# Eight tiles of the first layer turned by TensorE instead of by DMA, and the third weight loaded and split one layer later

### Which function is being tuned?

```python
h = relu(layernorm(x))
h = relu(gat(h, edges, W1, att_src1, att_dst1, b1))
x = x + gat(h, edges, W2, att_src2, att_dst2, b2)
h = relu(layernorm(x))
h = relu(gcn(h, W3, b3, edges))
return x + gcn(h, W4, b4, edges)
# gat: h = x @ W, softmax over each node's incoming edges, weighted sum of h[src]
# gcn: h = x @ W, scaled by degrees, summed over the incoming edges
# 2,500 edges and one self-loop for every node
```

### What was edited?

Eight tiles of layer 1, the numbers 48, 51, ... 69, are no longer crossed but turned by TensorE; they keep the early loading and the early turning time of crossed tiles. The wait of a DMA transpose for its buffer goes by the crossed tile six crossed tiles back and no longer by the tile six back. The third weight's load begins in window 111 (window 64 before), its reductions in window 114 (67), its maximum is taken in window 125 (78), and its splits run in windows 127 to 132 (122 to 127). The fourth weight's load moves from window 129 to 134, with its reductions.

```diff
-        self.crossed = layer == 1 and g >= FIRST_CROSSED or layer == 2 and g >= SECOND_CROSSED
-        self.turn_at = turn_at if turn_at is not None else g - 2 if self.crossed else g - 1
+        self.crossed = layer == 1 and g >= FIRST_CROSSED and g not in TURNED_BETWEEN or layer == 2 and g >= SECOND_CROSSED
+        self.early = layer == 1 and g >= FIRST_CROSSED or layer == 2 and g >= SECOND_CROSSED
+        self.turn_at = turn_at if turn_at is not None else g - 2 if self.early else g - 1
...
 FIRST_CROSSED = 6
+TURNED_BETWEEN = tuple(range(48, 70, 3))
...
-    W3_AT = SCATTERED - 2
...
+    crossed_tiles = [t for t in Q if t.crossed]
...
+    W3_AT = begin["2"] + 32
+    W3_SPLIT = begin["2"] + 48
...
-    W4_AT = begin["2"] + 50
+    W4_AT = W3_SPLIT + KC + 1
...
                 if t.xn >= KEEP:
-                    sp.wait_ge(h_ready, t.g - KEEP + 1)
+                    sp.wait_ge(h_ready, crossed_tiles[t.xn - KEEP].hr + 1)
...
                 for t in due(w + 3):
-                    if not t.by_pool and not t.crossed:
+                    if not t.by_pool and not t.early:
                         (load_x if t.layer == 1 else load)(t)
                 for t in due(w + 4):
-                    if t.crossed and t.layer == 1:
+                    if t.early and t.layer == 1:
                         load_x(t)
...
-                for layer, first in ((2, TURNED + 6), (3, begin["2"] + 43), (4, begin["3"])):
+                for layer, first in ((2, TURNED + 6), (3, W3_SPLIT), (4, begin["3"])):
...
             def all_max(layer):
                 pe.wait_ge(w_max, layer)
-                if layer == 3:
-                    pe.wait_ge(perm_ready, 1)
...
-                    if layer == 4:
+                    if layer > 2:
                         dve.wait_ge(e_stored, (ET + 1) * 16)
...
-                for layer, top_from, each, low_from in ((2, 22, 1, TURNED + 6), (3, W3_AT + 3, 2, begin["2"] + 43),
+                for layer, top_from, each, low_from in ((2, 22, 1, TURNED + 6), (3, W3_AT + 3, 2, W3_SPLIT),
...
                     if w == max_at[layer] + 1:
                         scale_w(layer)
+                        if layer == 3:
+                            grow3()
...
                 if w == begin["2"] + 4:
                     dinv_exact()
-                    grow3()
```

More of the change, by code:

```diff
@@ L261, in build @@
     max_at = {2: TURNED + 4, 3: W3_AT + 2 + 2 * KC, 4: begin["2m"] + 14}
-    W4_AT = begin["2"] + 50
+    W4_AT = W3_SPLIT + KC + 1
     assert W4_AT + 3 + 2 * KC <= max_at[4]
-    assert max_at[3] + 1 < EDGES[1]
+    assert W3_AT + 1 + 2 * KC > EDGES[1] + 2 * ET and max_at[3] + 1 < W3_SPLIT
     def gat_of(w):
```

### Where does the old version spend its time?

One profiled execution on the slowest core, in us unless ns is written; L12 is line 12 of the kernel. 1 busy time (PEld: TensorE's weight loads), 2 busy tenths in 40 slices (PEclk: granted clock), 3 DMA queues, 4 the chain that ended last, 5 costly groups with the idle time before them and its releaser, 6 DMA issues.

```text
span 2150.9 us, 34932 instructions
## 1 busy us (share of the span) xinstructions
PE 2097.0 (97%) x12917; PEld 1310.2 (61%) x12917; DVE 1409.9 (66%) x3210; ACT 918.8 (43%) x1289; POOL 906.6 (42%) x1106
## 2 busy tenths in 40 slices
PE   7999999899999999999999999999999999989997
PEld 4666665556666665666565666666666666656664
DVE  8989754334776779777877566456567447865552
ACT  4444454433454555444445444243344333333331
POOL 3221168614333321254544554443245622346662
PEclk9999999999999999999999999999999999999999
DMA  5988999995556549988887554466699636776552
GB/s 186 234 224 202 221 207 199 191 215 172 192 173 217 193 160 224 237 213 202 268 279 260 178 177 148 147 244 243 225 322 335 225 114 213 235 228 217 199 191 101
DMA packets 297487, 452.13 MB, mean 210 GB/s; under 512 B 193267, under 2 KB 193465, under 8 KB 297190
## 3 DMA queue, kind: packets, MB, share of 16 engines
q1 hardware_dynamic: 256950, 277.21, 47.3%
q0 software_dynamic: 40368, 172.69, 25.3%
HBM read 235.03 MB, written 179.98 MB: 193 GB/s over the span
## 4 chain that ended last, share of the span: by engine, by line
PE 90%; DMA 3%; DVE 3%; issue 1%; POOL 1%; ACT 1%; SPq 0%; POOLq 0%; DVEq 0%; ACTq 0%
PE ps_h L1130 70%; PE ps_h L1149 11%; PE ps_z L1091 5%; PE ps_e L1228 1%; PE ps_e L1229 1%; PE ps_e L1218 1%; PE ps_e L1219 1%; DMA row_x<-in_x,perm_x 1%; DMA row_in_wide<-rows,pos_agg 1%; DMA rows<-row_wide 1%; DMA edge_mem<-meta_rows 1%; DVE bn L1317 0%; PE ps_e L1171 0%; DVE pre L1339 0%; DMA w_raw<-in_L_gnn_W 0%
## 5 line engine op out<-in xcount | busy, mean ns | idle before, releaser
L1130 PE MATMUL ps_h<-w_hi,x_keep 128*128 128x384 f16 x2568 | 529.4, 327 | 9.5 <-issue 9.5
L1130 PE MATMUL ps_h<-w_hi,z_hi 128*128 128x384 f16 x1572 | 384.9, 327 | 0.4 <-DVE w_lo L1307 0.4
L1130 PE MATMUL ps_h<-w_lo,z_hi 128*128 128x384 f16 x1572 | 384.7, 327 | 0.0
L1130 PE MATMUL ps_h<-w_hi,z_lo 128*128 128x384 f16 x1572 | 384.6, 327 | 0.0
L1130 PEld LDWEIGHTS ps_h<-w_hi,x_keep 128*128 128x128 f16 x2568 | 249.9, 98 | 176.2 <-issue 15.8
L1130 PE MATMUL ps_h<-w_lo,x_keep 128*128 128x384 f16 x1284 | 314.8, 327 | 0.0
L948 ACT ACTIVATE row_wide<-ps_h,grow 128x768 f32<-128x768 f32 x159 | 143.0, 899 | 366.0 <-PE ps_h L1130 361.8
L763 POOL TENSOR_SCALAR veps<-mv 128x1 f32<-128x1 f32 x158 | 42.6, 269 | 456.1 <-DVE mv L1320 453.8
L1383 DVE TENSOR_TENSOR z_lo<-ps_z,z_hi 128x768 f16<-128x768 f32 x131 | 124.9, 953 | 156.0 <-ACT z_hi L961 155.4
L1130 PEld LDWEIGHTS ps_h<-w_lo,z_hi 128*128 128x128 f16 x1572 | 154.1, 98 | 102.3 <-issue 1.0
L1130 PEld LDWEIGHTS ps_h<-w_hi,z_lo 128*128 128x128 f16 x1572 | 154.0, 98 | 102.1 <-issue 0.7
(11 more groups left out here) (262 smaller groups left out, 3630.6 us busy)
## 6 DMA issues: line engine op xcount, KB each, us to landing
rows<-row_wide SPq DMA_DIRECT2D x159, 384.0 KB
rows<-row_wide SPq DMA_DIRECT2D x40, 385.5 KB
row_in_wide<-in_x SPq DMA_DIRECT2D x40, 384.0 KB, 4.2
row_in_wide<-rows SPq DMA_DIRECT2D x40, 384.0 KB, 4.8
x_rows<-pre SPq DMA_DIRECT2D x40, 384.0 KB, 3.6
res<-x_rows SPq DMA_DIRECT2D x40, 384.0 KB, 4.5
pure_rows<-row_wide SPq DMA_DIRECT2D x39, 384.0 KB
row_in_wide<-pure_rows SPq DMA_DIRECT2D x39, 384.0 KB, 5.4
```

Source lines behind the costliest of these rows:

```text
L1130: last = nc.tensor.matmul(ps_h[s][:, a, 0:HALF], zp[:, c, :], wp[:, c, a * HALF:(a + 1) * HALF], start=(c == 0 and zp is zh and wp is hi), ...
```

### How long did it take before?

| what | before |
|---|---|
| median of 3 runs | 2156.23 us |
| lowest to highest | 2155.01 to 2157.94 us |
| profiled execution: its time, its span | 2152.67 us, 2150.9 us |
| PE busy | 2097.0 us (97%) |
| DVE busy | 1409.9 us (66%) |
| ACT busy | 918.8 us (43%) |
| POOL busy | 906.6 us (42%) |

### Faster or slower?

The edit saved 0.72% of the run time.

| what | before | after |
|---|---|---|
| median of 6 runs | 2156.11 us | 2139.81 us |
| lowest to highest | 2155.01 to 2157.94 us | 2137.70 to 2143.12 us |
| profiled execution: its time, its span | 2152.67, 2150.9 us | 2137.70, 2135.9 us |
| PE busy | 2097.0 us (97%) | 2097.4 us (98%) |

The ratio is 0.9928, with a 95% interval of 0.9916 to 0.9940: the change took 16.3 us off, 12.9 to 18.1 us by the interval. TensorE's busy time is the same although eight turns of 5.2 us in all were added.

The account below looks back on a forecast made before the run. The prediction took TensorE, busy in 97% of the span, as the bound. Idling -9, clock -2, turns +5.2 and layer 2 +0.5 summed to -5.3 us, so about 2151 us, range 2145 to 2157.5 us.

Parts of the forecast that it names:

- the sum: Over the whole kernel: -9 - 2 + 5.2 + 0.5 = -5.3 us, so about 2151 us.
- TensorE is the limit, and the DMA work of the crowded stretch is what it waits for: Layer 1, 350 to 500 us: TensorE, busy in 97% of the span, idles 11.9 us as rows arrive too late.
- About 9 of 11.9 us of idling come back, and about 2 us of the low clock: Layer 1, 350 to 500 us: about 9 us of idling and about 2 us of the clock's loss come back.
- Eight turns cost 5.2 us on the path: Layer 1: eight added turns on TensorE at 0.65 us each, 5.2 us, lie wholly on the path.
- The third weight's work costs 0.5 us in layer 2: Layer 2, near 800 to 860 us: reductions before window 125 and later splits on busy VectorE cost 0.5 us more.
- What TensorE idles in layer 1 is all that can be won: Layer 1: what TensorE idles there, 11.9 us from 350 to 500 us, is what the change can win.
- The way to slower: the small scatters alone keep the queues full: Layer 1: only some 3 us of idling return; VectorE holds TensorE 2 to 3 us; about 2161 us; slower with 0.10.

### Why was the prediction too cautious?

The main cause of the measured outcome: the kernel before stalled in layer 1 for rows that DMA had not yet turned, and the change removed that stall. TensorE idled 12.1 us from 280 to 520 us before and 0.9 us after; when the same pair was run again, the two profiles showed 12.2 us from 250 to 520 us and 0.2 us. With 21 extra DMA transposes in that stretch the kernel before took 2186 us in place of 2149, and the changed one 2159.5 in place of 2139, so more transposing work there is enough to make the stall. The forecast was 2151 us, 2145 to 2157.5; measured were 2139.8 us. Of the 15.0 us between the two profiled spans, layer 1 gave 9.95 us and layers 3 and 4 gave 5.

The step that failed is the sum: it had 5.8 us for layer 1 (9 of idling and 2 of clock, less 5.2 of turns), where 9.95 us were measured, and nothing for the layers behind layer 2, where 5 us were. Point by point:

- *TensorE is the limit, and the DMA work of the crowded stretch is what it waits for.* Right. The waits for crossed tiles went from 8.8 us to none.
- *About 9 of 11.9 us of idling come back, and about 2 us of the low clock.* These terms were sized too small. Of the idling nearly all came back, 11.0 us, and the stretch at the lower clock gave 2.6 us (47.44 to 44.85 us). Beyond both, layer 1 won about 1.6 us more: it is 9.95 us shorter with 5.2 us of turns inside, so 15.2 us were won in all, against the 11 us forecast. Nearly all of the 1.6 us lies in the stops, for which the sum had no term: a tile that ends at a stop takes 6.01 us in place of 5.85 us, 0.16 us that the profile counts as busy, and nine of ten stops are gone.
- *Eight turns cost 5.2 us on the path.* Right. The chain shows 0.65 or 0.66 us each. With the same turns put at tiles 18 to 39, where DMA keeps up, the kernel took 2145.3 us against 2139.8 us without any: 5.6 us paid and nothing back.
- *The third weight's work costs 0.5 us in layer 2.* Right in kind and near in size, though the first pair hides it. In every profile of a kernel with the weight moved TensorE waits 0.5 us near 800 us for rows that come late behind VectorE's added reductions. The kernel before happened to wait 0.7 us for a crossed tile near there in its first profile; in its second it did not wait there at all, and the lead of the changed kernel fell from 13.9 to 13.1 us in layer 2.
- *What TensorE idles in layer 1 is all that can be won.* Wrong by 5 us, a third of the difference between the two spans and the largest single miss. They arose in layers 3 and 4, where tiles wait for gathered rows and the change edits nothing. When the pair was run again, the lead fell from 13.1 to 12.2 us in layer 3 and grew to 16.3 us in layer 4. In layer 4 two profiles of one and the same kernel (the turns alone) differ by 2.7 us, 2.2 against 4.9 us of waits. So the layer 3 part was luck; the layer 4 part came twice, but its cause stays open.
- *The way to slower: the small scatters alone keep the queues full.* It did not occur. All 79 scatters stayed, the DMA share stayed at 1.2, and the stall still went.

Behind the terms for layer 1 stands an assumption: that the stall read from one profile belongs to the program. It does not. The kernel before took 2156.1, 2149.1, 2146.4 and 2140.8 us in four sets of runs, two of them on one chip, and a kernel that does the same work up to 405 us stalled 0.47 us from 350 to 400 us in one execution and 2.28 us in another, where the first profile of the kernel before showed 4.07. The changed kernel took 2139.8 and 2139.1 us in its two sets, neither of them beside the kernel before at 2140.8 or 2146.4 us. Its gain was 16.3 us when first measured and 10.0 us (ratio 0.9951, 0.9936 to 0.9967) when the pair was run again: it goes with the level at which the kernel before happens to run.

Of the two parts, neither alone is the cause. The turns alone took 2142.6 us and the weight's move alone 2142.8 us beside a kernel before at 2146.4 us, and 2141.3 and 2139.8 us beside one at 2140.8 us. Profiles of the turns alone show 1.7 and 1.9 us of waits in layer 1, those of the weight's move alone 1.2 and 4.0 us, so either one lightens the stretch. Whether their gains add was not measured, as the whole change did not run beside them. The turns end every wait up to 400 us in four profiles out of four; with the load moved as well the wait for the metadata near 445 us is 0.9 or 0.2 us and not 1.7 or 1.9 us. Not settled are what makes DMA later in one set than in another, and whether the DMA engines or the queue that issues the transposes gives out first.

The Trainium skill's page "VectorE: DVE Perf Modes", section "Rules for kernel authors", advises TensorE for turning 128x128 where a result in PSUM is fine, and the DMA crossbar otherwise. The runs here agree where DMA delivers the tiles late (the turns alone took 2142.6 us beside 2146.4 us) and differ elsewhere: in this kernel, which TensorE bounds, the eight turns were paid in full at tiles 18 to 39, and at tiles 48 to 69 they won nothing in the set in which the kernel before took 2140.8 us.

### What carries over to other kernels?

Where two engines can do one job and the cheap one is crowded only in a known stretch, move a few pieces of the job there and nowhere else; the same pieces moved elsewhere are pure cost. Work without a deadline (a weight that is needed 90 tiles later) should not be loaded in that stretch either; try this first, as it put nothing on TensorE in layer 1, where the turns put 5.2 us. And before a stall of one profile is booked as winnable, take a second profile, in another set of runs: this one was 12 us in two executions, and the median of the same kernel moved by 15 us between sets.

### What did the runs show of the hardware?

- A DMA transpose of 128x768 f16, 192 KB, moved as 800 packets under 512 B; 16 fewer of them took 12,799 of 193,267 such packets out of the kernel.
- In the second profile of the kernel before, with waits of up to 4.3 us, the granted clock averaged 0.93 from 350 to 400 us and 0.97 over the 100 us behind, so part of these stretches ran at the lower level (1.2 GHz); in the changed kernel beside it, which waited 0.2 us there, it stayed at 1.00. In the second profile of the weight's move alone, with 4.0 us of waits and none over 2.3 us, it stayed at 1.00 too. A stall can so cost more than its idling, but need not.
- A stop of TensorE cost 0.16 us that the profile counts as busy: a tile of 36 matmuls took 5.85 us in unbroken work and 6.01 us with a stop behind it.
- In the first profile of the kernel before, from 300 to 450 us, the packets of 256 B, which are those of the transposes, made 0.74 of the DMA share of 1.25, and the packets of 3,072 B, which are the rows of plain loads and stores, 0.48. A packet of 256 B took 18 ns at the median, one of 3,072 B 121 ns: so per byte, at the median, the transposes took 1.8 times as long.
- The time of one unchanged kernel moved by 15 us between sets of runs, and by 5.6 us between two sets on the same chip.
